# Attention steps in groups of three on TensorE, with six buffers of exponentials

### What is the reference?

```python
def _L1_attn_ref(x, gamma, w_qkv, w_out):          # 16 heads of 64
    xn = rms_norm(x, gamma)
    q, k, v = heads(xn @ w_qkv)
    sim = jnp.einsum('bhid,bhjd->bhij', q * scale, k)
    attn = jax.nn.softmax(sim, axis=-1)
    out = jnp.einsum('bhij,bhjd->bhid', attn, v)
    return merge_heads(out) @ w_out
```

### What was edited?

TensorE takes three steps at a time. It issues the three `sim` of the next group, then the three `av` of this one. Rounds of fills keep their contents and their order; of each six steps' three rounds, the first stands behind the first `av` of the even group, the second ahead of the three `av` of the odd group, and the third behind them. Each `sim` now has its own wait for the exponential that frees its bank. The exponentials get six buffers instead of four; a small tensor of the first layer moves to make room.

```diff
-        p("sexp", [128, 4, 1024], BF16)
+        p("sexp", [128, NX, 1024], BF16)          # NX = 6
-        p("gap", [128, 8560], F32)
+        p("gap", [128, 8272], F32)
...
     def sim(t):
...
-        if t % 2 or t < 4:
-            wait(e, K.a_ex, t - 2)
+        wait(e, K.a_ex, t - 2)
...
     def av(t):
         if s == 0:
             wait(e, K.v_att, n)
-        if t % 2 or t == 64 * NU - 2:
+        if 3 * (t // 3) + 5 >= 64 * NU:
             e.wait_ge(K.a_ex, t + 1)
...
-    for k in range(NR):
-        if k + 1 < NR:
-            sim(2 * k + 2)
-            sim(2 * k + 3)
-        for f in ROUND[k]:
-            fill(f)
-        av(2 * k)
-        av(2 * k + 1)
+    def fills(k):
+        if k < NR:
+            for f in ROUND[k]:
+                fill(f)
+
+    sim(2)
+    for g in range((64 * NU + 2) // 3):
+        steps = [t for t in range(3 * g, 3 * g + 3) if t < 64 * NU]
+        for t in range(3 * g + 3, 3 * g + 6):
+            if t < 64 * NU:
+                sim(t)
+        k = 3 * (g // 2)
+        if g % 2:
+            fills(k + 1)
+        for t in steps:
+            av(t)
+            if g % 2 == 0 and t == 3 * g:
+                fills(k)
+        if g % 2:
+            fills(k + 2)
...
 # act_attn
-        wait(e, K.p_av, t - 3)
+        wait(e, K.p_av, t - NX + 1)
```

More of the change, by code:

```diff
@@ L36 @@
 NH = 64
+NX = 6
 def had(j, k):
@@ L116, in alloc @@
     g("selw", [128, G, 5], BF16)
-    g("cent_b", [128, G, 16], BF16)
     g("ebias_bc", [128, 16], F32)
@@ L166, in alloc @@
         p("ws3", [128, 8, 256], F32)
+        p("cent_b", [128, G, 16], BF16)
         with contextlib.ExitStack() as s3:
@@ L1524, in av @@
             for i in range(4):
-                m = e.matmul(out=K.pb[6][:, i * 66:i * 66 + 65], lhsT=K.sexp[:, t % 4, half * 512 + i * 128:half * 512 + (i + 1) * 128],
+                m = e.matmul(out=K.pb[6][:, i * 66:i * 66 + 65], lhsT=K.sexp[:, t % NX, half * 512 + i * 128:half * 512 + (i + 1) * 128],
                              rhs=K.va[:, (u // 2) % 2, jb, u % 2, h, 0:65], start=(jb == 0 and i == 0), stop=(jb == 15), skip_group_check=True)
@@ L1583, in act_attn @@
             roots(u)
-        wait(e, K.p_av, t - 3)
+        wait(e, K.p_av, t - NX + 1)
         e.wait_ge(K.p_sim, t + 1)
-        e.activation(out=K.sexp[:, t % 4, :], in_=K.pbH[t % 3][:, 0:1024], func=AF.Exp, bias=K.ebs[:, u % 2, 4 * h + c:4 * h + c + 1]).then_inc(K.a_ex, 1)
+        e.activation(out=K.sexp[:, t % NX, :], in_=K.pbH[t % 3][:, 0:1024], func=AF.Exp, bias=K.ebs[:, u % 2, 4 * h + c:4 * h + c + 1]).then_inc(K.a_ex, 1)
 def dve_attn(K, e):
```

### What did one profiled run look like?

One profiled execution on the slowest core, in us unless ns is written; L12 is line 12 of the kernel. 1 busy time (PEld: TensorE's weight loads), 2 busy tenths in 40 slices (PEclk: granted clock), 3 DMA queues, 4 the chain that ended last, 5 costly groups with the idle time before them and its releaser, 6 DMA issues.

```text
span 2262.6 us, 56402 instructions; the slowest of 8 cores (2221.4 to 2262.6 us)
## 1 busy us (share of the span) xinstructions
PE 2051.1 (91%) x20842; PEld 1285.5 (57%) x20842; DVE 998.0 (44%) x2384; ACT 1458.3 (64%) x1561; POOL 702.9 (31%) x833
## 2 busy tenths in 40 slices
PE   3699999998899996678899989989999999999999
PEld 2244444444455543336566666666776667666667
DVE  4755555575122231884444344345333333333323
ACT  3434444431122222763898889889999999999983
POOL 3100000035345453313453353434213232222324
PEclk9899999999899998899999999999999999999999
DMA  9787888999797884873213322312253222322236
GB/s 214 198 158 159 166 151 153 131 139 247 243 298 250 260 232 168 261 245 103 64 38 101 90 65 74 111 55 76 72 140 93 57 82 62 95 67 76 58 117 202
DMA packets 141494, 315.22 MB, mean 139 GB/s; under 512 B 22614, under 2 KB 71766, under 8 KB 137260
## 3 DMA queue, kind: packets, MB, share of 16 engines
q0 software_dynamic: 34096, 127.25, 27.8%
q1 hardware_dynamic: 95756, 163.64, 23.1%
q10 hardware_dynamic: 11376, 20.71, 2.4%
HBM read 377.91 MB, written 117.18 MB: 219 GB/s over the span
## 4 chain that ended last, share of the span: by engine, by line
PE 77%; DVE 7%; DMA 5%; ACT 4%; issue 4%; DVEq 2%; another core or an unknown queue 1%; POOL 1%; ACTq 0%; SPq 0%; POOLq 0%
PE pbH L1511 12%; PE pbH L915 11%; PE pbH L1457 11%; PE pbH L1525 10%; PE pbH L1487 6%; PE pbH L1496 5%; PE pbH L523 4%; PE pbH L500 4%; PE pbH L443 3%; PE pbH L1483 3%; PE pbH L527 2%; PE pbH L900 1%; DMA wq_b<-wqT 1%; PE pbH L1461 1%; ACT sexp L1586 1%
## 5 line engine op out<-in xcount | busy, mean ns | idle before, releaser
L1586 ACT ACTIVATE sexp<-pbH,ebs 128x1024 bf16<-128x1024 f32 x1024 | 1069.6, 1115 | 96.5 <-PE pbH L1511 53.7
L1525 PE MATMUL pbH<-va,sexp 128*128 128x65 bf16 x8192 | 339.4, 194 | 26.8 <-DVE att L1666 17.6
L1511 PE MATMUL pbH<-qx,kx 64*128 64x512 bf16 x2048 | 321.3, 388 | 24.1 <-ACT sexp L1586 20.5
L1525 PEld LDWEIGHTS pbH<-va,sexp 128*128 128x128 bf16 x8192 | 318.1, 98 | 42.4 <-issue 32.2
L1457 PE MATMUL pbH<-xn,wqk_b 128*128 128x256 bf16 x2048 | 271.0, 276 | 2.9 <-SPq L275 2.2
L929 ACT CAST yb<-pbH 128x1024 bf16<-128x1024 f32 x79 | 79.9, 1012 | 287.2 <-PE pbH L915 164.6
L1457 PEld LDWEIGHTS pbH<-xn,wqk_b 128*128 128x128 bf16 x2048 | 184.5, 98 | 129.3 <-issue 108.5
L915 PE MATMUL pbH<-wsl,xgT 128*128 128x512 bf16 x1024 | 232.7, 381 | 3.7 <-DMA wsl<-wb,widx 3.0
L1331 POOL TENSOR_TENSOR sqs<-kx 128x256 bf16<-128x256 bf16 x128 | 78.5, 614 | 424.7 <-DVE kx L1605 418.1
L630 ACT ACTIVATE sg<-pbH 128x1024 bf16<-128x1024 f32 x64 | 65.5, 1024 | 169.7 <-PE pbH L500 169.7
L915 PEld LDWEIGHTS pbH<-wsl,xgT 128*128 128x128 bf16 x1024 | 97.9, 98 | 111.0 <-issue 5.9
(11 more groups left out here) (248 smaller groups left out, 2902.0 us busy)
## 6 DMA issues: line engine op xcount, KB each, us to landing
wb<-Wr POOLq DMA_DIRECT2D x16, 2048.0 KB, 23.7
yd<-yb ACTq DMA_DIRECT2D x79, 256.0 KB
xr<-x1f SPq DMA_DIRECT2D x64, 256.0 KB
out<-xo SPq DMA_DIRECT2D x64, 256.0 KB, 2.4
xn<-x SPq DMA_DIRECT2D x20, 512.0 KB, 5.5
x1d<-xn SPq DMA_DIRECT2D x20, 512.0 KB, 12.1
ohl<-wqkv SPq DMA_DIRECT2D x40, 256.0 KB
x1p<-x1d SPq DMA_DIRECT2D x18, 512.0 KB
```

Of the source, the lines that this page charges most:

```text
L1511: m = e.matmul(out=K.pb[2 * (t % 3) + half][:], lhsT=K.kx[rows, u % 2, lay, jb * 128:(jb + 1) * 128], rhs=K.qx[rows, u % 2, lay, c * TC:(c ...
L1525: m = e.matmul(out=K.pb[6][:, i * 66:i * 66 + 65], lhsT=K.sexp[:, t % 4, half * 512 + i * 128:half * 512 + (i + 1) * 128], rhs=K.va[:, (u ...
L1586: e.activation(out=K.sexp[:, t % 4, :], in_=K.pbH[t % 3][:, 0:1024], func=AF.Exp, bias=K.ebs[:, u % 2, 4 * h + c:4 * h + c + 1]).then_inc( ...
```

### How fast was the old version?

| | |
|---|---|
| median of 3 runs | 2268.31 us (2264.63 to 2400.61) |
| profiled execution: time, span of its slowest core | 2264.2 us, 2262.6 us |
| attention stage in the span | about 1054 to 2240 us |
| PE / ACT / DVE busy, share of the span | 91% / 64% / 44% |
| exponentials, L1586 on ACT | 1024, 1069.6 us busy, 1115 ns each |
| value products, L1525 on PE | 8192, 339.4 us busy, 194 ns each |
| score matmuls, L1511 on PE | 2048, 321.3 us busy, 388 ns each |
| PE idle before L1525, put down to `att` (1050 to 2262 us) | 17.6 us, 11 times |
| PE / ACT busy in 1800 to 2000 us, granted clock | 195.8 / 194.4 us, 1.00 |
| PE / ACT busy in 1200 to 1400 us, granted clock | 188.2 / 175.3 us, 0.95 |

### Did it help?

The edit cost 10.7% of the run time.

The changed kernel took 2515.92 us (median of 5 runs, 2497.04 to 2718.58), the kernel before 2264.63 us beside it: a ratio of 1.107, 95% interval 1.102 to 1.112, slower by about 240 us. The profiled execution took 2500.69 us.

What follows compares the result with a forecast made beforehand. The prediction took TensorE to set the attention stage's pace, with its new pauses nearly all on the path. +100 + 24 - 20 gave about 100 us, less 15 for coinciding stalls or clock: 2350 us, range 2305 to 2390, slower 87%.

Steps and rivals of the forecast that it cites:

- A pause of 1.00 us in 85 places, 0.3 to 0.5 more where two fills are emptied first: Attention stage, head changes inside groups of three: TensorE waits for VectorE's division, 85 times, costing 85 to 110 us.
- The three score banks cover no such pause: Attention stage: three score banks can't hide the head-change and fill-bank pauses, so nearly all their time lies on the path.
- 15 us taken off for pauses that coincide with old ones or for clock given back: Whole sum: 15 us deducted for stalls that coincide with today's pauses or give back granted clock.
- Two rounds of fills with only three products between: Attention stage: 0.87 us of products against 1.17 us of emptying, 0.3 us for perhaps 80 of 171, 24 us.
- 20 us saved by fewer blocks of scores: Attention stage: score blocks fall from 512 to 342; six steps take 1.50 instead of 1.62 us, saving 20 us.
- The predicted +82 us: Net slowdown, nearly all in the attention stage: +100 + 24 - 20, about 100 us, less 15; forecast 2350 us.
- more buffers would buy nothing: Attention stage: more buffers of exponentials gain nothing more, since value products already find their exponentials ready.

### Why the prediction had the direction and missed the size

The main cause of the 240 us is the new order of TensorE's work, which acts in two ways. The first is the head changes. In 85 places the first value product of a head now stands right behind the last one of the head before, both use the same PSUM bank, and TensorE stands still until VectorE has divided; in 42 more places VectorE now empties a round of fills before it divides. Together that is 154.4 us of waits after, 17.6 before. With a fill put back into the 85 gaps and the division taken first, these waits were 5.3 us, and the kernel gained 74 us with full exponentials and 135 us with exponentials of half the columns. The second is the uneven feeding of ScalarE. With exponentials of half the columns the grouping cost 49 us less than with full ones, and 110 us less once the head changes were mended. The two share about 61 us, so neither can be called the larger without saying which goes first.

1. *A pause of 1.00 us in 85 places, 0.3 to 0.5 more where two fills are emptied first: 85 to 110 us.* The places, the count and the mechanism held; the size was low. The step from head to head has a median of 1.22 us in the 30 places where VectorE empties one fill first and 1.55 us in the 53 where it empties two, against 0.03 from product to product. All 85 steps add up to 140 us, 138 more than without a pause. What two fills add was right; the 1.00 us was 0.2 too small. It counted from the start of the scores that followed before, 0.13 us after the last product's start, where a next product would have started after 0.03. And it was taken from a round in which the products of two steps (0.58 us) stood behind the fill, while in a group only one step's (0.29 us) stand there: VectorE begins the reciprocal 0.40 us (one fill) or 0.73 us (two) after the start of the last product, where it was 0.30 and 0.49 before. The 42 other head changes had no term in the sum; their waits are 35 us, against 7 before.

2. *The three score banks cover no such pause, so nearly all of it lies on the path, and the terms can be added.* This step failed. With the waits for the division almost gone (154.4 to 5.3 us), the kernel gained 74 us and not 149. The forecast took TensorE as the only limit of the stage and looked at ScalarE only for whether products wait for exponentials, although in 1800 to 2000 us of the kernel before ScalarE was busy for 194.4 us and TensorE for 195.8. It never asked whether ScalarE still gets its tiles evenly. One round of fills now stands in one group and two in the next, so the groups last 2.74 and 4.11 us (medians where no head changes inside), while ScalarE needs about 3.1 for three exponentials and has three banks of scores to live on. It idles in the long group and is waited for right behind the short one (43 us in 82 waits at the third score there, of 74.6 us in all); what it lost is not made up. Six steps with no head change went from a median of 6.52 to 7.33 us by this and by the waits of point 4. Halving the columns of the exponential took 49 us more off the changed kernel than the 19 us that it took off the kernel before (240 against 191 us of cost). This term was absent from the sum.

3. *15 us taken off for pauses that coincide with old ones or for clock given back.* Nothing was given back. In the profiled executions the median granted clock of the second die's cores fell from 0.976 to 0.961. On core 5 that is (1 - 0.961) x 2 x 2499 = 195 us at 1.2 GHz instead of (1 - 0.976) x 2 x 2226 = 107, the rest at 2.4 GHz. If TensorE were the limit in all of the 88 us more, that would be up to 44 us. But the 0.976 is a high one: in seven more executions of the kernel before this die's median was 0.968 to 0.973, and from 0.970 the same working gives up to 30 us. No run isolates it. The slowest core had 0.963 with the head changes mended, 0.959 with short exponentials, 0.966 with both, and 0.972 in the kernel before with short exponentials, so part of the gain of the third may be clock.

4. *Two rounds of fills with only three products between: 24 us of waiting for the fill bank.* This held as the change stands: the waits of fills for VectorE are 29 us, against 3 before, mostly 0.3 us each. But these waits, too, were partly covered. With both causes removed the grouping still cost 56 us, and TensorE's waits in the stage came to 108 us, against 50 in the kernel before with the same short exponentials. Of the 58 us more, the fills' waits for VectorE make 38 (49 against 11) and waits for ScalarE 22 (36.7 against 14.2), while the division's fell by 7. Why even short exponentials are waited for more was not traced.

5. *20 us saved by fewer blocks of scores.* The saving is there in each block: three steps take 0.75 us to the next start where two took 0.54. But every second block now follows a fill instead of value products. From a statistics matmul to the scores it is 0.20 us, to value products 0.11. 171 x 0.09 = 15 us, an estimate from these two steps, takes most of the saving away.

The Trainium skill, in "TensorEngine Tiling (Array Packing)", section "Key Properties", says that changing the tiling mode drains TensorE. The trace fits it: the scores use 64 rows of the array and everything else 128, and the next work starts 0.54 us after two steps, while a third step adds only 0.75 - 0.54 = 0.21 us, so that two would need 0.42.

Put together, the cost is 240 us: 135 for the head changes, 49 for ScalarE and 56 left with both mended, or, taken the other way round, 74, 110 and 56. The predicted +82 us had a low first term and no second. Of the third it had next to nothing, since its 24 us of bank waits were set against the 20 us saved. The six buffers had no part in it: alone, in the order of before, they gave a ratio of 1.000 (0.995 to 1.005). That more buffers would buy nothing was predicted and held.

### What carries over to other kernels?

When steps are regrouped, list for every consumer that shares a bank with its successor what now stands between the two, and price the gap by the whole queue of the engine that must clear it, not by its last operation. Gaps that still hold work need the same look: here 42 of them cost 35 us because fills had moved to where VectorE had to empty them first. Then do the same for the feeding of each other busy engine: with three banks ahead of an engine that is busy 194 us of 200 where the leader is busy 196, work of 2.7 and 4.1 us in turn costs more than the mean of the two. Terms that share such slack don't add, in the loss or in the mending; test them together as well as one by one.

### What did the runs show of the hardware beyond that?

An exponential of 512 columns took 686 ns and one of 1024 columns 1117 ns, so 0.84 ns a column and about 0.25 us that doesn't depend on the columns. Six in a row took 6.14 us, so each starts 1.00 us after the one before, and 0.11 us of two neighbours overlap. A less busy TensorE was granted no higher clock: in 1800 to 2050 us it was busy for 206 instead of 244 us on core 0, and its clock there was 0.98 instead of 1.00.

The kernel keeps VectorE out of a PSUM bank while TensorE writes it, so no run shows what happens otherwise. The Trainium skill, "PSUM — Partial Sum Buffer", section "PSUM bank collisions raise a hardware error", says that two engines on the same bank and partitions at once are not arbitrated but raise an error. By that, the head changes can't be mended by putting the next head into the free half of the same bank.
